# Attention and three convolutions: weight preparation split over two gaps of the first step, and both halves of the probabilities transposed together

## What was changed

Four things. Ahead of the first step VectorE takes the maxima of band 2 before the second weights, and scales that band's first half between the combination and the split of these weights. The preparation of the third weights is cut in two: the sums come before the addition of x in the first step, the rest between the two scalings. The synchronising engine issues the copy within dt sooner in the first step. In the repeated step TensorE turns both halves in one place after convolution 3, waiting for both halves of the probabilities, and VectorE makes the second scaling ahead of the first low-part subtraction.

```diff
-        def whole_weights(engine, wait, raw, wf, half, stage):
+        def sum_weights(engine, wait, raw, wf, half, stage):
             g0, g1, g2 = (raw[:, :, t] for t in range(3))
             engine.tensor_tensor(half, g0, g2, ALU.add).then_inc(stage, 1)
             wait(stage, 1)
             engine.tensor_tensor(wf[:, 1], half, g1, ALU.add)
             engine.tensor_tensor(wf[:, 2], half, g1, ALU.subtract).then_inc(stage, 1)
+
+        def end_weights(engine, wait, raw, wf, stage):
             wait(stage, 2)
-            engine.tensor_copy(wf[:, 0], g0)
-            engine.tensor_scalar(wf[:, 3], g2, -1.0, None, ALU.mult)
+            engine.tensor_copy(wf[:, 0], raw[:, :, 0])
+            engine.tensor_scalar(wf[:, 3], raw[:, :, 2], -1.0, None, ALU.mult)
             return engine.tensor_scalar(wf[:, 1:3], wf[:, 1:3], 0.5, None, ALU.mult)
...
@@ -359,12 +361,18 @@
+                def keep_t():
+                    sp.wait_ge(conv1_done, G * 8 + 8)
+                    sp.dma_start(dt[:, 0:1], dt[:, RP:RP + 1]).then_inc(t_kept, 16)
+
+                if p is None:
+                    keep_t()
                 if att >= ASK:
                     sp.wait_ge(scores_done, b * 8 + 24)
                     load_xs(b + 3)
                     load_xc(b + 3)
-                sp.wait_ge(conv1_done, G * 8 + 8)
-                sp.dma_start(dt[:, 0:1], dt[:, RP:RP + 1]).then_inc(t_kept, 16)
+                if p is not None:
+                    keep_t()
@@ -646,10 +654,9 @@
-            def await_turn(b, half):
-                if half == 0:
-                    pe.wait_ge(y_ready, b * 2 + 4)
-                pe.wait_ge(prob_ready, b * 2 + (half + 5))
+            def await_turns(b):
+                pe.wait_ge(y_ready, b * 2 + 4)
+                pe.wait_ge(prob_ready, b * 2 + 6)
@@ -732,13 +739,12 @@
-                conv3_tile(G, k, 3, (lambda: await_turn(b, 0)) if att == ASK else None)
+                conv3_tile(G, k, 3, (lambda: await_turns(b)) if att == ASK else None)
                 if att == ASK:
-                    turn(b + 2, 0)
+                    for half in range(2):
+                        turn(b + 2, half)
                 begin2(G, k, 0, b, att)
-                go_on2(G, k, 0, (lambda: await_turn(b, 1)) if att == ASK else None)
-                if att == ASK:
-                    turn(b + 2, 1)
+                go_on2(G, k, 0)
                 begin2(G, k, 1, b, att)
...
             for part in range(2):
                 t_inputs(None, 0, 0, part)
+            maxima(2)
             dve.wait_ge(w2_in, 16)
             combine_weights(nc.vector, dve.wait_ge, raws[2], w2_mid, half2, w2_stage)
-            maxima(2)
+            scale(2, 0)
             split_weights(nc.vector, dve.wait_ge, raws[2], w2h, w2l, w2_mid, w2_stage).then_inc(w2_ready, 1)
-            scalings(2)
+            scale(2, 1)
@@ -1102,16 +1111,18 @@
                 dve.sem_inc(out_ready)
+                dve.wait_ge(w3_in, 16)
+                sum_weights(nc.vector, dve.wait_ge, raws[3], w3f, half3, w3_stage)
                 add_x(k, b, par)
                 inputs(G, k, CONV1, 0)
                 max_scores(b + 2, 0)
                 u_low(G, k, 0)
                 max_scores(b + 2, 1)
                 inputs(G, k, CONV1, 1)
-                scalings(b + 2)
+                scale(b + 2, 0)
+                end_weights(nc.vector, dve.wait_ge, raws[3], w3f, w3_stage).then_inc(w3_ready, 1)
+                scale(b + 2, 1)
                 u_low(G, k, 1)
-                dve.wait_ge(w3_in, 16)
-                whole_weights(nc.vector, dve.wait_ge, raws[3], w3f, half3, w3_stage).then_inc(w3_ready, 1)
                 t_inputs(G, b, par, 0)
                 t_inputs(G, b, par, 1)
@@ -1152,9 +1163,8 @@
                 middle(G, k, CONV3)
                 if att == ASK:
                     scale(b + 2, 0)
+                    scale(b + 2, 1)
                 u_low(G, k, 0)
-                if att == ASK:
-                    scale(b + 2, 1)
                 outer3(G, k)
                 u_low(G, k, 1)
                 finish(G, k, b)
```

More of the change, by code:

```diff
@@ L1081, in _ @@
             dve.wait_ge(w1_in, 48)
-            whole_weights(nc.vector, dve.wait_ge, raws[0], w1f[0], half1[:, 0], w1_stage[0])
+            sum_weights(nc.vector, dve.wait_ge, raws[0], w1f[0], half1[:, 0], w1_stage[0])
+            end_weights(nc.vector, dve.wait_ge, raws[0], w1f[0], w1_stage[0])
             scalings(0)
-            whole_weights(nc.vector, dve.wait_ge, raws[1], w1f[1], half1[:, 1], w1_stage[1]).then_inc(w1_ready, 1)
+            sum_weights(nc.vector, dve.wait_ge, raws[1], w1f[1], half1[:, 1], w1_stage[1])
+            end_weights(nc.vector, dve.wait_ge, raws[1], w1f[1], w1_stage[1]).then_inc(w1_ready, 1)
             maxima(1)
```

## The program it belongs to

```python
q = jnp.einsum('bhwd,de->bhwe', x, Q_P)
k = jnp.einsum('bhwkd,de->bhwke', stk, K_P)
v = jnp.einsum('bhwkd,de->bhwke', stk, V_P)
scores = jnp.einsum('bhwke,bhwe->bhwk', k, q) * mask
alpha = jax.nn.softmax(scores, axis=-1)
attn = jnp.einsum('bhwk,bhwke->bhwe', alpha, v)
t = x + attn
t_in = t
t = jax.nn.relu(_conv(t, ff1_kernel, ff1_bias))
t = jax.nn.relu(_conv(t, ff2_kernel, ff2_bias))
t = jax.nn.relu(_conv(t, ff3_kernel, ff3_bias))
return t_in + t
```

## Where the time went without the edit

| | |
|---|---|
| median of 3 runs | 2048.15 us (2045.99 to 2048.24) |
| profiled execution, its own time | 2048.02 us |
| its span | 2046.2 us |
| TensorE matmul busy | 2005.9 us (98%) |
| VectorE busy | 1812.7 us (89%) |
| ScalarE busy | 1088.3 us (53%) |
| share of TensorE in the chain that ended last | 96% |
| share of VectorE in that chain | 2% |
| TensorE busy from 40 to 80 us | 6.26, 6.47, 7.64 and 6.70 us of each 10 |
| TensorE busy from 100 to 150 us | 10.00 us of each 10 |
| VectorE idle ahead of the addition of x in the first step | 2.49 us |

### Its profile

One profiled execution on the slowest core, in us unless ns is written; L12 is line 12 of the kernel. 1 busy time (PEld: TensorE's weight loads), 2 busy tenths in 40 slices (PEclk: granted clock), 3 DMA queues, 4 the chain that ended last, 5 costly groups with the idle time before them and its releaser, 6 DMA issues.

```text
span 2046.2 us, 62137 instructions
## 1 busy us (share of the span) xinstructions
PE 2005.9 (98%) x23930; PEld 1243.7 (61%) x23930; DVE 1812.7 (89%) x2503; ACT 1088.3 (53%) x3086; POOL 4.0 (0%) x22
## 2 busy tenths in 40 slices
PE   5899999999999999999999999999999999999998
PEld 4666566566675565565566665665667665665654
DVE  5898998989989989989989989989989989899886
ACT  5545545645545545555555555555456456455432
POOL 0000000000000000000000000000000000000000
PEclk8999999999999999999999999999999999999999
DMA  8555555455555555555555555554555554554542
GB/s 199 136 168 164 141 166 164 141 167 168 142 169 169 144 162 164 152 158 156 165 159 155 168 158 146 168 163 140 167 162 149 168 165 141 167 168 142 158 140 93
DMA packets 286055, 320.90 MB, mean 157 GB/s; under 512 B 87802, under 2 KB 220218, under 8 KB 279482
## 3 DMA queue, kind: packets, MB, share of 16 engines
q1 hardware_dynamic: 284814, 319.68, 54.2%
q10 hardware_dynamic: 1168, 0.24, 0.1%
HBM read 150.23 MB, written 33.82 MB: 90 GB/s over the span
## 4 chain that ended last, share of the span: by engine, by line
PE 96%; DVE 2%; ACT 1%; issue 0%; DMA 0%; ACTq 0%; DVEq 0%
PE conv_banks L513 32%; PE conv_banks L473 16%; PE conv_banks L538 14%; PE side_banks L538 13%; PE side_banks L452 6%; PE side_banks L431 4%; PE conv_banks L411 3%; PE side_banks L440 3%; PE side_banks L462 3%; PE side_banks L423 2%; ACT prob L774 1%; DVE work L1054 0%; DMA kt_sb<-kt 0%; DVE negmax L938 0%; ACT relued L833 0%
## 5 line engine op out<-in xcount | busy, mean ns | idle before, releaser
L513 PE MATMUL conv_banks<-dodd,w3f 128*64 128x512 f32 (+1 forms) x1592 | 482.3, 578 | 4.0 <-DVE work L1021 2.4
L513 PE MATMUL conv_banks<-deven,w3f 128*64 128x512 f32 (+1 forms) x1592 | 482.2, 578 | 0.0
L774 ACT ACTIVATE prob<-side_banks,negmax 128x100 f32<-128x100 f32 x1024 | 345.1, 379 | 147.6 <-DVE negmax L938 147.6
L473 PE MATMUL conv_banks<-dt,w1f 128*64 128x256 f32 (+4 forms) x4240 | 378.3, 372 | 2.5 <-ACT y L781 2.5
L473 PEld LDWEIGHTS conv_banks<-dt,w1f 128*64 128x64 f32 (+1 forms) x4240 | 239.7, 135 | 116.1 <-issue 40.1
L513 PEld LDWEIGHTS conv_banks<-dodd,w3f 128*64 128x64 f32 x1592 | 148.2, 137 | 228.6 <-issue 210.8
L774 ACT ACTIVATION_READ_ACCUMULATOR prob<-side_banks,negmax 128x1 f32 x1024 | 247.8, 242 | 0.0
L513 PEld LDWEIGHTS conv_banks<-deven,w3f 128*64 128x64 f32 x1592 | 152.3, 137 | 139.0 <-issue 133.8
L786 ACT COPY rq<-conv_banks 128x512 f32<-128x512 f32 x128 | 69.0, 594 | 297.7 <-PE conv_banks L411 297.7
L1054 DVE TENSOR_TENSOR work<-side_banks,work 128x1024 f32<-128x1024 f32 (+1 forms) x130 | 154.8, 1244 | 78.2 <-PE side_banks L538 78.2
L791 ACT COPY probt<-side_banks 100x1024 f32<-100x1024 f32 x128 | 130.3, 1020 | 154.0 <-PE side_banks L440 154.0
(11 more groups left out here) (108 smaller groups left out, 3321.2 us busy)
## 6 DMA issues: line engine op xcount, KB each, us to landing
xk<-x_keys SPq DMA_DIRECT2D x64, 800.0 KB
xc<-x_bands SPq DMA_DIRECT2D x63, 650.0 KB, 4.9
xr<-x_bands SPq DMA_DIRECT2D x260, 128.0 KB, 2.9
dodd<-dodd SPq DMA_DIRECT2D x65, 512.0 KB, 5.6
out<-work SPq DMA_DIRECT2D x64, 512.0 KB, 4.1
dt<-dt SPq DMA_DIRECT2D x65, 256.0 KB, 4.9
deven<-deven SPq DMA_DIRECT2D x65, 256.0 KB, 6.0
duh<-duh SPq DMA_DIRECT2D x65, 256.0 KB, 2.3
```

The source lines that it names most:

```text
L473: mm = nc.tensor.matmul(bank[(LOWER, UPPER)[o], n * 256 + lo * 64:n * 256 + hi * 64], w1f[i][rows, m, s, o * C:o * C + C], dt[rows, lo + s ...
L513: mm = nc.tensor.matmul(bank[rows, lo_ * 128:hi_ * 128], w3f[:, m, s, odd * C:odd * C + C], source[:, lo_ + s // 2:hi_ + s // 2, m], start ...
L774: last = nc.scalar.activation(prob[:, g, a], score_banks[g // 2][:, g % 2, a * KEYS:(a + 1) * KEYS], ACT.Exp, bias=negmax[:, g, a:a + 1], ...
```

## On the chip

Run time stayed within half a per cent, down by 0.28%.

| | before | changed |
|---|---|---|
| median | 2048.24 us (9 runs, 2045.99 to 2050.19) | 2043.67 us (9 runs, 2039.65 to 2047.59) |
| ratio | | 0.9972, 95% interval 0.9963 to 0.9981 |
| profiled execution, its own time | 2048.02 us | 2043.67 us |
| its span | 2046.2 us | 2041.9 us |
| TensorE matmul busy | 2005.9 us | 2007.3 us |

The kernel is faster by 4.6 us by the medians, by 5.7 us by the ratio and by 3.9 to 7.6 us by its interval. The runs of the changed kernel lie 8 us apart, those of before 4 us.

A forecast was written before the change was run, and what follows sets the result against it. TensorE, busy for 98% of the span, was taken to bound the kernel. Terms 2.3 + 3.0 + 1.2 + 1.0 = 7.5 us, of which 7 were kept, gave 2041 us from 2048.15, between 2036.5 and 2045.0.

The forecast's parts named there:

- the first tap products of convolution 1 start 2.3 us sooner: Start-up: taking the maxima of band 2 before the second weights removes nearly all of a 2.48 us TensorE gap, 2.3 us.
- the third weights cost 3.0 us of waiting at the end of the first step: End of first step: cutting the third weights' preparation in two saves 3.0 us of TensorE's 3.30 us wait for middle sums.
- half of the preparation fits into VectorE's pause of 2.49 us: First step: half of the third weights' preparation, about 3.3 us long in all, moves into VectorE's 2.49 us idle for the value product.
- 1.2 us come back from the slow clock behind that wait: First step, behind the wait for middle sums: eight value products and those around them run faster with less idleness, 1.2 us.
- the joined turn gives 0.01 to 0.05 us a step, 1 us in all: Repeated step: merging the transposes spares one change of operand shape, 0.01 to 0.05 us a step; 1 us counted.
- the second half's probabilities are there in time: Repeated step: probabilities ready before the joined turn; if late, 0.2 us in each of 60 steps, ending at 2053 us.

## Review

### Why the prediction was right in direction and range and wrong in some of its terms

**The outcome.** The prediction was 2041.0 us within 2036.5 to 2045.0 us, faster; measured were 2043.67 us, 4.6 us below the kernel before (ratio 0.9972, 0.9963 to 0.9981). Direction and range held; the gain counted was 7 us. The main causes are two: the joined turn, which makes every repeated step 0.05 us shorter (31.00 to 30.95 us, 2.69 us from step 2 to step 60 with the first step counted as 0; alone it made the kernel 2045.77 us from 2048.24 us, ratio 0.9989), and the third weights in two gaps, which take away a wait of 3.30 us at the end of the first step (alone, with the sooner copy within dt, 2044.83 us, ratio 0.9976). For the joined turn the traces are sharper than the times: in all four kernels that have it, steps 2 to 59 took 1792.3 to 1792.5 us, in all four without it 1795.1 us. The third part, the maxima ahead of the second weights, gave nothing that can be measured (alone 0.9996, 0.9987 to 1.0005; added to the third weights 0.9976 beside 0.9976). Neither interval rules out the 2.3 us counted for it, but the two other parts alone gave 2.5 and 3.4 us by the medians, together 5.9 us, and the whole gave 4.6 us, which leaves nothing for a third that these medians could show. That the time came out within 3 us of the forecast was luck in part: a term of 2.3 us brought nothing measurable, and one of 1 us brought 2.7 us.

**Step: "the first tap products of convolution 1 start 2.3 us sooner" was wrong.** TensorE had been idle for 2.48 us ahead of them, and the trace put this down to the copies of y. That was the wait that ended last; the next one stood right behind it. The product for the queries of band 3 directly ahead of these tap products needs a load for which TensorE waited until 41.3 to 43.6 us in six of eight executions. In the changed kernel the load was there at 43.05 us and the tap products started at 44.19 us instead of 44.94 us; in the execution of before it had been there at 41.26 us. With the joined turn undone TensorE came early and waited 3.31 us for that load. Over all traces in which this load goes behind that of the third weights, the tap products started at 43.01 to 44.73 us in four executions with the maxima ahead and at 44.69 to 45.49 us in three without, so something is gained there, and it moves with the load. The prediction named this load as the next limit and still counted 2.3 of 2.48 us. With the load issued ahead of the third weights' the tap products started at 42.90 us, and again no gain was shown (ratio 0.9969 beside 0.9972): 0.57 us went as a wait for the split second weights, the rest behind it, where a stretch at 1.2 GHz ended later, and the second step began at 76.83 us beside 76.84 us. The Trainium skill, page "DMA: Bandwidth & Descriptors", section "Queues, rings and completion order", says that on each of a queue's engines descriptors are consumed in the order of the ring. The traces don't decide it: with 768 KB fewer ahead of it the load of band 3 was there before TensorE wanted it at 41.78 us, but with them ahead of it it was there at 41.26 us once and at 41.88 to 43.60 us in five other executions.

**Step: "the third weights cost 3.0 us of waiting at the end of the first step" was right.** TensorE's wait for the middle sums was 3.30 us and is gone; the stretch that held it shrank from 7.91 to 4.60 us with the third weights alone, and that kernel gained 3.4 us by the medians. **That half of the preparation fits into VectorE's pause of 2.49 us was wrong in the changed kernel.** The pause was one of a VectorE that had been ahead of TensorE. With convolution 1 early the sums began at 53.31 us, just before the value product ended, and the addition of x began at 55.25 us; TensorE waited 2.28 us for it instead of 0.72 us. With these sums moved behind the addition the wait was 0.72 us again and the stretch around it 7.65 us instead of 9.17 us. With the joined turn undone in the changed kernel, in an execution whose tap products ran partly at 1.2 GHz, the same order cost nothing (0.72 us): whether a gap is one depends on which engine leads there.

**Step: "1.2 us come back from the slow clock behind that wait" was not borne out as a term.** The stretch did get faster: eight value products took 1.14 us instead of 2.09 us, at a granted clock of 1.00 where before had 0.57 from 78 to 82 us. But the slow stretches didn't become fewer. The changed kernel's profiled execution had 1.2 GHz from 34 to 40, 58 to 63, 71 to 74 and 2013 to 2016 us, where that of before had 2.4 GHz; that of before had it from 44 to 48 and 78 to 82 us, where the changed one had 2.4 GHz. One minus the granted clock, summed over stretches of 1 us, gives 6.8 us in both from 16 to 56 us, 5.1 us against 1.7 us before from 56 to 96 us, and 1.7 us against 0.0 us from 1990 to 2040 us; not all of it was on the path. The last goes with a lead of 5.10 us at the start of step 60 that was 4.3 us at the end. And in two executions in which the first step ran at full speed at its end, 1.2 us and 1.5 us were lost in the second step instead, to the transfers of the kept rows, for which the addition of x waited 1.85 us and 2.10 us. The nine runs of the changed kernel fit a part of the clock: mean granted clock 0.997 and 2039.65 us, 0.996 and 2040.97 us, 0.993 or 0.994 and 2043.35 to 2045.74 us for six, 0.992 and 2047.59 us. In other kernels the two go together less closely: with the joined turn alone a mean of 0.993 stood beside 2045.28 to 2048.74 us. The Trainium skill, page "TensorE: Matmul & The Clock Gate", section "What's actually happening", says that a gate passes half or all of the clock by how busy the engine has lately been; the rows agree in that only 0.50 and 1.00 last for longer stretches, and that each slow stretch named here came behind a pause of TensorE, of 1.7 to 3.3 us. A term of the size of such a stretch can't be counted on from one trace.

**Step: "the joined turn gives 0.01 to 0.05 us a step, 1 us in all" had the mechanism right and the sum too small.** It is 0.0464 us a step (2.69 us by 58), inside the range, which was named without a row, but near its upper end, so that 2.7 us came where 1 us was counted. The price of a change from the transposes to the products of convolution 2 can be read before the change is made: the second pair behind a turn starts 0.31 to 0.32 us after the first, where other pairs are 0.23 us apart, so it costs 0.08 us, once a turn. One of two is spared; 32 transposes in one go took 0.91 us (1025.23 to 1026.14 us) against 0.46 and 0.42 us for two times 16, which gives 0.03 us back and leaves 0.05 us. What the 0.08 us consist of no run here tells: between the last transpose and the second pair both the shape of the weights (64x100, then 64x128) and the columns streamed (64, then 512) change, and a first weight load stands there too.

**Step: "the second half's probabilities are there in time" was right.** The wait for them, the strongest way to a slower kernel (0.2 us a step, 12 us in all), never came: the second scaling began at 1022.29 us and took 0.99 us, and the transposes began at 1025.23 us. With the joined turn alone the steps took 30.95 us as well.

What stays open: how much faster the changed kernel would be with its sums behind the addition of x, or with the load of band 3 first. The traces show 1.5 us and 1.3 us gained in one place each, the second of them lost again by the second step; the times (2043.25 us and 2042.77 us beside 2043.67 us) don't separate from it.

### What to carry to other kernels

Where one engine is busy throughout, price a reordering by start-to-start distances of that engine's instructions at each change of operand shape, and multiply by the loop: 0.05 us a step, in no list of waits, was worth about half of the gain. The wait that a trace names before an instruction is the last of several; before its length is counted as a gain, look for what the instruction right ahead waited for and what the other engine does in the pause that is to be filled. Compare step starts of two traces, not only their ends: that separates a loop's gain of 2.7 us from a start-up that moves by several us from run to run.

### What the runs showed of the hardware that I had not expected

The same pause led to different clocks. Near the end TensorE is idle for 2.12 us ahead of the same products of convolution 3 in both kernels: the changed one ran at 1.2 GHz there (0.50 from 2013 to 2016 us), the one before at 1.00 throughout. Ahead of the last part of the first step both are idle for 1.67 us: the changed one ran at 1.2 GHz from 71 to 74 us, the one before at 1.00. Timeline of the changed kernel, then of before:

```profile
2013.45 2.82 PE L521 MATMUL conv_banks<-dodd,w3f 128*64 128x512 f32 x5 [2.12 <-DVE work L1027]
```

```profile
2018.57 1.93 PE L513 MATMUL conv_banks<-dodd,w3f 128*64 128x512 f32 x6 [2.12 <-DVE work L1021]
```

Ahead of the value product of the start-up TensorE was idle for 2.69 us in the changed kernel, for 2.42 us with the load of band 3 first and for 2.40 us with the joined turn undone; the first two then ran at 1.2 GHz from 34 to 40 us, the third at 2.4 GHz. In the third the same stretches read:

```profile
34.00:40.00 6.00, 4.34 (x152) 3.88 (x146) 5.93 (x9) 3.65 (x13) 0.00 (x0) 1.00 1.02 228
58.00:63.00 5.00, 3.88 (x39) 3.63 (x41) 4.76 (x6) 5.00 (x27) 0.00 (x0) 1.00 0.89 211
```

The 32 transposes behind that pause took 1.95 us in the changed kernel and 1.10 us in this one. The runs of one kernel lie up to 8 us apart, while nearly all of its repeated steps agree within 0.01 us.
